# Centering and scaling of the head rows on GpSimd in two operations

### What is the reference?

```python
h = jnp.einsum('hst,htd->hsd', C / (normalizer + EPS), vh)
h = h.transpose(1, 0, 2).reshape(Slen, D)
mu = h.mean(axis=-1, keepdims=True)
var = h.var(axis=-1, keepdims=True)
return (h - mu) / jnp.sqrt(var + LN_EPS) * ln_scale
...
x = x + jnp.tanh(g_xattn[0]) * _L0_xattn_ref(_layernorm(x, axis=-1), ctx_1024, ctx_1024, ...)
x = x + jnp.tanh(g_ffn[0]) * _L0_ffn_ref(_layernorm(x, axis=-1), ...)
```

### What does the change do?

The single VectorE operation that computed `(hn - mean) * ls` is gone. GpSimd does the same in two, a subtraction of the mean into `h_sc` and a product with `ls` in place, right after the head rstd of the same sequence. A new semaphore orders the two, and a wait keeps `h_sc` from being overwritten before the residual two sequences earlier has read it.

```diff
+        hc_done = sem("hc_done")
...
+            def head_center(b):
+                k = b % 2
+                pool.wait_ge(h_stat, b + 1)
+                if b >= 2:
+                    pool.wait_ge(x1_done, b - 1)
+                nc.gpsimd.tensor_scalar(h_sc[:, k], hn[:, k].rearrange("p h e -> p (h e)"), h_mv[:, b % 2, 0:1], None,
+                                        ALU.subtract).then_inc(hc_done, 1)
+                pool.wait_ge(hc_done, b + 1)
+                nc.gpsimd.tensor_tensor(h_sc[:, k], h_sc[:, k], ls[:], ALU.mult).then_inc(hsc_done, 1)
+
...
                 if live(b - HEAD_LAG, B):
                     head_rstd(b - HEAD_LAG)
+                    head_center(b - HEAD_LAG)
...
-            def head_center(b):
-                k = b % 2
-                dve.wait_ge(h_stat, b + 1)
-                nc.vector.scalar_tensor_tensor(out=h_sc[:, k], in0=hrow[:, k], scalar=h_mv[:, k, 0:1], in1=ls[:],
-                                               op0=ALU.subtract, op1=ALU.mult).then_inc(hsc_done, 1)
-
...
-                if live(b - RES_LAG, B):
-                    head_center(b - RES_LAG)
```

### What did one profiled run look like?

One profiled execution on the slowest core, in us unless ns is written; L12 is line 12 of the kernel. 1 busy time (PEld: TensorE's weight loads), 2 busy tenths in 40 slices (PEclk: granted clock), 3 DMA queues, 4 the chain that ended last, 5 costly groups with the idle time before them and its releaser, 6 DMA issues.

```text
span 613.7 us, 15566 instructions
## 1 busy us (share of the span) xinstructions
PE 531.0 (87%) x6053; PEld 460.4 (75%) x6053; DVE 382.3 (62%) x846; ACT 279.7 (46%) x495; POOL 299.8 (49%) x422
## 2 busy tenths in 40 slices
PE   7987678878643268999999999999999999999992
PEld 6874566666413146989989989889889889899892
DVE  5945989989749636853853853853853764764610
ACT  3663567666535524542542542632632632632410
POOL 7601566565625672073464563563554554541244
PEclk9997999999995678999999999999999999999997
DMA  8902133334720135036236236236226336320233
GB/s 269 352 23 42 53 93 101 98 121 125 264 70 1 17 88 179 4 59 167 53 52 172 53 46 179 52 43 180 53 34 182 59 34 181 61 34 4 32 35 35
DMA packets 55558, 56.80 MB, mean 93 GB/s; under 512 B 12896, under 2 KB 51264, under 8 KB 55376
## 3 DMA queue, kind: packets, MB, share of 16 engines
q1 hardware_dynamic: 43216, 39.00, 20.1%
q0 software_dynamic: 12288, 17.05, 17.3%
HBM read 37.68 MB, written 18.35 MB: 91 GB/s over the span
## 4 chain that ended last, share of the span: by engine, by line
PE 71%; DVE 7%; POOL 7%; ACT 6%; issue 5%; DMA 2%; SPq 1%; ACTq 0%; DVEq 0%; POOLq 0%
PE ps L1115 10%; PE ps L1113 10%; PE ps L1114 10%; PE ps L1097 10%; PE ps L1099 10%; PE ps L1098 10%; PE ps L1082 2%; ACT xn L763 2%; PE ps L921 2%; ACT decay L747 2%; PE ps L893 1%; PE ps L1013 1%; POOL x_rstd L597 1%; PE ps L904 1%; POOL xg L654 1%
## 5 line engine op out<-in xcount | busy, mean ns | idle before, releaser
L666 POOL DMA_INDIRECT out_dram<-y_w,s_ix x64 | 103.5, 1618 | 162.0 <-ACT y_w L850 150.0
L1113 PE MATMUL ps<-w2h,hh 128*128 128x256 f32 x512 | 145.2, 284 | 0.0
L1115 PE MATMUL ps<-w2h,hl 128*128 128x256 f32 x512 | 144.1, 281 | 0.0
L1114 PE MATMUL ps<-w2l,hh 128*128 128x256 f32 x512 | 144.0, 281 | 0.0
L840 ACT ACTIVATE hf<-ps,b_cols 128x512 f32<-128x512 f32 x128 | 88.1, 689 | 81.3 <-PE ps L1099 80.4
L1097 PE MATMUL ps<-xh,w1h 128*128 128x512 f32 x256 | 101.8, 398 | 2.9 <-DVE xl L1523 2.9
L1098 PE MATMUL ps<-xl,w1h 128*128 128x512 f32 x256 | 101.6, 397 | 0.0
L1099 PE MATMUL ps<-xh,w1l 128*128 128x512 f32 x256 | 101.6, 397 | 0.0
L1114 PEld LDWEIGHTS ps<-w2l,hh 128*128 128x128 f32 x512 | 96.4, 188 | 0.0
L1113 PEld LDWEIGHTS ps<-w2h,hh 128*128 128x128 f32 x512 | 96.4, 188 | 0.0
L1115 PEld LDWEIGHTS ps<-w2h,hl 128*128 128x128 f32 x512 | 96.4, 188 | 0.0
(11 more groups left out here) (196 smaller groups left out, 853.0 us busy)
## 6 DMA issues: line engine op xcount, KB each, us to landing
w_raw<-in_L_ffn_w_dram SPq DMA_DIRECT2D x16, 1024.0 KB, 7.3
x_all<-in_x_dram SPq DMA_DIRECT2D x8, 512.0 KB, 8.2
c_all<-in_ctx_dram SPq DMA_DIRECT2D x8, 512.0 KB, 8.6
xn_scratch<-xn SPq DMA_DIRECT2D x16, 256.0 KB, 2.4
out_dram<-x_all SPq DMA_DIRECT2D x8, 512.0 KB, 3.8
v_low<-in_ctx_dram SPq DMA_DIRECT2D x32, 64.0 KB
out_dram<-zero_tile SPq DMA_DIRECT2D x1, 1024.0 KB, 10.7
b_all<-in_L_ffn_b_dram SPq DMA_DIRECT2D x1, 1024.0 KB, 6.3
```

The lines of the kernel that those rows point to most:

```text
L666: nc.gpsimd.indirect_dma_start(out, bass.IndirectOffsetOnAxis(ap=s_ix[:, k, j:j + 1], axis=0), y_w[:, k, j], None, compute_op=ALU.add).the ...
L1113: nc.tensor.matmul(o, hh[:, k, m, js], w2h[:, wk, m], start=(m == 0), stop=False)
L1114: nc.tensor.matmul(o, hh[:, k, m, js], w2l[:, wk, m], start=False, stop=False)
L1115: last = nc.tensor.matmul(o, hl[:, k, m, js], w2h[:, wk, m], start=False, stop=(m == HC - 1))
```

### How fast was the old version?

| what | value |
|---|---|
| time, median of 3 runs | 615.85 us (615.47 to 616.28) |
| the profiled execution's own time | 615.61 us |
| its span in the trace | 613.7 us |
| TensorE busy | 531.0 us (87%) |
| VectorE busy | 382.3 us (62%) |
| ScalarE busy | 279.7 us (46%) |
| GpSimd busy | 299.8 us (49%) |
| 90 to 110 us: TensorE, VectorE, ScalarE, GpSimd busy | 16.39, 18.67, 13.78, 11.86 us |
| mean granted clock of TensorE | 0.956 of full |

### What happened to the run time?

The edit cost 4.9% of the run time.

The changed kernel took 646.48 us (median of four runs, 642.52 to 647.17) against 615.93 us of the kernel before, whose median is here one of four runs as well. The ratio is 1.0493, 95% interval 1.0456 to 1.0529: about 30.5 us slower. The profiled execution took 646.29 us, its span is 644.5 us, against 615.61 and 613.7 us before.

A forecast was written before the change was run, and what follows sets the result against it. It took a two-step loop of waits through GpSimd as the bound: 19 to 27 us over 32 steps, GpSimd's idle count alone 7 to 21, routing and experts unchanged. It took 21 us, predicting 637 us, range 626 to 648.

The forecast's parts named there:

- VectorE's 0.50 us a step was not worth having: Sequence loop: VectorE is nearly full, so losing 0.50 us a step looks worth having, but VectorE is not the only bound.
- the pair becomes part of a loop of waits over two steps: Between decays two sequences apart: the two GpSimd operations stretch 6.67 us to 7.9 to 8.4, 0.6 to 0.85 a step.
- GpSimd's idle time of 1.0 us a step is less than what is added: GpSimd in the loop: 1.25 to 1.7 us added exceeds its idle time, at least 0.2 us a step on top.
- The lengths of the two operations: GpSimd's new 128x256 operations: subtraction about 0.5 us, product about 0.6 us, 1.25 us with issue, up to 1.7 possible.
- the prediction's own sum: Sequence loop: the lengthened two-step chain of waits adds 0.6 to 0.85 us a step, 19 to 27 us over 32 steps.
- the residual waits little: VectorE's residual in the loop: it waits little itself, as the weighted product is ahead of it; no size given.
- a product beside VectorE may be slow: GpSimd's product: a 128x256 one took 1.59 us while VectorE worked, so up to 1.7 us for both operations.

### Why was the prediction right about the direction and short on the size?

The main cause: the two new operations take 0.94 and 0.73 us of GpSimd in every one of 32 steps, at a place where GpSimd's work feeds the next steps. The time between decays went from 3.33 to 4.23 us. The kernel before with two such operations that nobody used, VectorE's centering left alone, took 650.4 us, against 646.5 us of the change: occupying GpSimd suffices. The following points take the prediction step by step.

**That VectorE's 0.50 us a step was not worth having: right.** Nothing of it shows in the even steps. In the changed kernel two steps take 8.34 us at full clock, of which the pair is 1.76 us; the other 6.58 us are what two even steps took before, 6.60 us. VectorE had less to do and waited ahead of the weighted product instead, 21.8 us in 16 steps, of which 14.1 us were for the decay. What the relief did give is small: the kernel with the pair added and the centering kept on VectorE was about 4 us slower than the change. GpSimd's row mean took 0.51 to 0.53 us there in 16 of 32 steps, each time where it began just behind the start of VectorE's centering, and 0.24 us in the change. 16 times 0.28 us is 4.5 us; that this explains the 4 us is read from such rows and was not isolated.

**That the pair becomes part of a loop of waits over two steps: right.** It runs decay, weighted product, residual, head statistics, GpSimd's head and row rstd, normalised row, transpose, decay. Two of its links are only the order of work on one engine: the residual behind the weighted product, and the row variance behind what GpSimd does for the head rows. A pair of only 64 columns, which left GpSimd idle time, cost 13 us behind the head rstd (627.8 us) and 6 us behind the row bias (621.0 us), where it isn't a link. From 110 us on, at full clock in both, the step was 3.82 and 3.45 us. With the product moved to VectorE ahead of the residual, GpSimd's load fell to 3.27 us, under the old step of 3.33 us, and the kernel still took 640.5 us: its step was 4.05 us, where the sum over the loop gave 3.98 us.

**That GpSimd's idle time of 1.0 us a step is less than what is added: right, and it weighs nearly as much as the loop.** The full pair behind the row bias left GpSimd without a gap, 4.06 us a step, and took 643.2 us. The same pair in the loop took 650.4 us. Part of these 7 us can be TensorE's clock, which was lower in the second. So the changed kernel has two limits close together, 4.06 us of occupancy and 4.17 us of loop at full clock. Undoing one alone gives back little: with the product back on VectorE ahead of the residual 6 of the 30.5 us came back.

**The lengths of the two operations: this step failed.** The prediction put 0.5 us for the subtraction, since it has one input tensor, and 0.6 us for the product, 1.25 us with issue. It allowed up to 1.7 us. They took 0.94 and 0.73 us, and 1.76 us in the chain. The operation with one tensor and a scalar for each partition is the dearer one: from 64 to 256 columns it grew from 0.46 to 0.94 us, 2.5 ns a column, the product from 0.32 to 0.73 us, 2.1 ns a column. "GPSIMD Engine Reference" of the Trainium skill, section 3.1, has 4497 ns for a two-input addition of 2048 columns; an estimate from that page is 0.56 us for 256 columns at 2.2 ns each, and the product's slope agrees. Its 0.73 us lie above that estimate by a part that doesn't grow with the columns, some 0.19 us by the two widths. Section 4.1 of the same page calls one-input operations "roughly line-rate"; the subtraction at 2.5 ns a column differs from that, and the measurement decides.

With the right lengths the prediction's own sum holds: half of 1.76 us is 0.88 us a step on top of 3.33, 4.21 us, against 4.23 measured. It had 0.6 to 0.85 us. That the means come within 0.02 us is in part luck, as 4.23 us is a mean over short intervals at the start and long ones at a lower clock; the firm comparison is that of the even steps at full clock, 6.60 us with 1.76 us added against 8.34 us.

**That the residual waits little, and that a product beside VectorE may be slow: the first right except at both ends of the loop, the second not borne out here.** The residual sat idle 0.1 us in 16 steps of the loop, but 7.5 us over the last three steps of the tail and 2.4 us over the first three of the loop. The prediction's upper bound came from a 128x256 operation of the routing that took 1.59 us. That one is an addition, and it began at 198.59 us, when VectorE was in an operation on two tensors in SBUF that lasted until 199.5 us. In the loop the product took 0.72 to 0.74 us in all 32 steps. In 22 of them VectorE's weighted product, which reads one of its tensors from PSUM, ran beside it, and in the others nothing. So the bound of 1.7 us for the pair came near the measured 1.76 us by luck: the length was looked for in the product, and it was in the subtraction.

**What the prediction left out.** The tail of the loop: after the last decay the pair still goes through GpSimd for the last sequences, and the routing began 4.2 us later after it than before. And TensorE's clock: it stood at 1.00 in the old loop and at 0.80 in the mean from 60 to 150 us in the slower one. The intervals allow this at most some 7 us; runs of the changed kernel at a mean clock of 0.936 and of 0.924 to 0.932 lie 4 to 5 us apart. No run isolates it, and what made the clock fall stays open. In sum, the loop cost 27.8 us where the prediction took 21. Of these, 1.0 us came in the first five intervals, in which the pipeline fills. In the 26 behind them 0.88 us each, 22.9 us, is the pair at its measured length, and 3.9 us are left for the slower clock and for uneven steps. The tail cost 4.2 us, and the parts before and behind were some 1 us shorter: 30.8 us of the span.

### What carries over to other kernels?

In a software pipeline over engines, count an added operation in two ways: against the idle time of the engine that gets it, and against the loop of waits that runs through it, divided by the number of steps that this loop spans. In these runs the larger one came near the cost, and an engine with idle time left can still set the pace. Where an operation must be added, put it behind the work that other engines wait for: the same pair of 64 columns cost 13 us ahead of the row rstd and 6 us behind the row bias.

### What did the runs show of the hardware?

VectorE's operations lengthen GpSimd's in some pairs only. The subtraction of 64 columns took 0.46 us behind the head rstd, and 0.73 us where it started with VectorE's residual, whose inputs are two tensors in SBUF. The row mean took 0.24 us in most places and 0.52 us where it began just behind the start of VectorE's centering, which also reads two. The changed kernel's own subtraction, beside which VectorE ran nothing or operations with an input in PSUM or on few columns, took between 0.941 and 0.959 us in all 32 steps. "SBUF — State Buffer" of the Trainium skill, section "SBUF: two separate sides", has GpSimd and VectorE share one pair of ports as an exclusive lock, which a VectorE operation with two SBUF inputs takes against a GpSimd one that reads SBUF; these rows agree with it on which pairs are slow.

The subtraction of a per-partition scalar (0.94 us) was slower on GpSimd than the product of two tensors of the same shape (0.73 us). On VectorE the product took 0.42 us, and the single operation that did both took 0.50 us.
